# First adjacency loaded in halves on two queues, and its masks and row maxima taken half by half

### What is the reference?

```python
h = einsum('bni,io->bno', x, W)            # 4 heads of 32
e_i, e_j = <h, a[:, :32]>, <h, a[:, 32:]>   # left and right vectors
e = leaky_relu(e_i[:, :, :, None] + e_j[:, :, None, :], 0.2)
e = where(adj > 0, e, -9e15)
attn = softmax(e, axis=-1)
x = layernorm(x + einsum('bhnm,bhmd->bhnd', attn, h))
```

### What was edited?

The second half of the first graph's adjacency is issued on ScalarE's queue, right behind xT of graph 0 and ahead of the left vectors and identity; the first half stays on SyncE's queue. VectorE makes the first mask, the left vectors, the maxima of tile 0 for the first pair of heads, and only then the second mask and the maxima of tile 1. The semaphore that tells of the mask gets a second one beside it for the first half. Nothing else in the order of any engine is changed.

```diff
             sp.dma_start(cst[:, 0:FIRST], consts[:, 0:FIRST]).then_inc(sem("w0_loaded"), 16)
-            for t in range(NT):
-                sp.dma_start(adj_sb[0][:, t, :], adj[0][:, t, :]).then_inc(sem(f"adj_loaded_0_t{t}"), 16)
+            sp.dma_start(adj_sb[0][:, 0, :], adj[0][:, 0, :]).then_inc(sem("adj_loaded_0_t0"), 16)
             load_xT(1)
             load_adj(1)
...
             act.dma_start(xT_sb[0][:], xT[0]).then_inc(sem("xT_loaded_0"), 16)
+            act.dma_start(adj_sb[0][:, 1, :], adj[0][:, 1, :]).then_inc(sem("adj_loaded_0_t1"), 16)
             act.dma_start(cst[:, FIRST:EARLY], consts[:, FIRST:EARLY]).then_inc(sem("ident_loaded"), 16)
             act.dma_start(xT_sb[3][:], xT[3]).then_inc(sem("xT_loaded_3"), 16)
...
+            def first_edges(t):
+                dve.wait_ge(sem(f"adj_loaded_0_t{t}"), 16)
+                dve.tensor_scalar(edge0[0][:, t, :], adj_sb[0][:, t, :], 0.0, NEG, ALU.is_le, ALU.mult)\
+                    .then_inc(sem("l0_edge" if t == NT - 1 else "l0_first_edge"), 1)
...
-            def maxima(a, hp, g):
+            def maxima(a, hp, g, t=None):
                 dve.wait_ge(sem(f"l{a}_spread_p{hp}"), g + 1)
-                dve.wait_ge(sem(f"l{a}_edge"), g + 1)
+                if t == 0:
+                    dve.wait_ge(sem("l0_first_edge"), 1)
+                else:
+                    dve.wait_ge(sem(f"l{a}_edge"), g + 1)
...
-                for t in range(NT):
+                for i in tiles_of(t):
...
-                last.then_inc(sem(f"l{a}_max_p{hp}"), 1)
+                if t != 0:
+                    last.then_inc(sem(f"l{a}_max_p{hp}"), 1)
...
-            extend0(1); edges0(0); extend0(0); maxima(0, 0, 0); maxima(0, 1, 0); edges0(1); floors(0, 0); edges0(2)
+            extend0(1); first_edges(0); extend0(0); maxima(0, 0, 0, t=0); first_edges(1); maxima(0, 0, 0, t=1)
+            maxima(0, 1, 0); edges0(1); floors(0, 0); edges0(2); ...
```

More of the change, by code:

```diff
@@ L879, in normalised @@
                 return last
+            def first_edges(t):
+                dve.wait_ge(sem(f"adj_loaded_0_t{t}"), 16)
+                dve.tensor_scalar(edge0[0][:, t, :], adj_sb[0][:, t, :], 0.0, NEG, ALU.is_le, ALU.mult)\
+                    .then_inc(sem("l0_edge" if t == NT - 1 else "l0_first_edge"), 1)
             def edges0(g):
-                if g == 0:
-                    for t in range(NT):
[L885 to L890, removed]
+                dve.wait_ge(sem(f"adj_loaded_{g}"), 16)
+                dve.tensor_scalar(edge0[g][:], adj_sb[g][:], 0.0, NEG, ALU.is_le, ALU.mult).then_inc(sem("l0_edge"), 1)
             def pads(g):
@@ L909, in edges1 @@
                     .then_inc(sem("l1_edge"), 1)
-            def maxima(a, hp, g):
+            def maxima(a, hp, g, t=None):
                 dve.wait_ge(sem(f"l{a}_spread_p{hp}"), g + 1)
-                dve.wait_ge(sem(f"l{a}_edge"), g + 1)
+                if t == 0:
+                    dve.wait_ge(sem("l0_first_edge"), 1)
+                else:
+                    dve.wait_ge(sem(f"l{a}_edge"), g + 1)
                 src = place[f"spread{a}{hp}", g, None]
-                for t in range(NT):
+                for i in tiles_of(t):
                     for h in range(PAIR):
-                        at = t * HEADS + PAIR * hp + h
+                        at = i * HEADS + PAIR * hp + h
                         last = dve.tensor_tensor_reduce(
-                            out=sc[g][:, hp, t, h, :], in0=(edge0, edge1)[a][g][:, t, :], in1=src[:, h * N:(h + 1) * N],
+                            out=sc[g][:, hp, i, h, :], in0=(edge0, edge1)[a][g][:, i, :], in1=src[:, h * N:(h + 1) * N],
                             scale=1.0, scalar=-3.0e38, op0=ALU.add, op1=ALU.max,
                             accum_out=small[a][g][:, 0, at:at + 1])
-                last.then_inc(sem(f"l{a}_max_p{hp}"), 1)
+                if t != 0:
+                    last.then_inc(sem(f"l{a}_max_p{hp}"), 1)
             def floors(a, g):
@@ L1066, in _ @@
             dve.memset(ones[:], 1.0).then_inc(sem("setup_ones"), 1)
-            extend0(1); edges0(0); extend0(0); maxima(0, 0, 0); maxima(0, 1, 0); edges0(1); floors(0, 0); edges0(2)
-            maxima(0, 1, 1); pads(0); maxima(0, 0, 1); maxima(0, 1, 2); edges1(0); maxima(0, 0, 2); floors(0, 1)
-            pads(1); floors(0, 2); pads(2); extend1(); edges1(1); finish0(0); edges1(2); edges0(3); norm0(0)
-            maxima(0, 0, 3); maxima(0, 1, 3); pads(3); floors(0, 3); edges1(3); maxima(1, 0, 0); maxima(1, 1, 0)
@@ L1071, in _ @@
[L1071 to L1080, removed]
@@ L1081, in _ @@
-            finish3(1); finish3(2); twice_x3(3, t=0); twice_x3(3, t=1); finish3(3, t=0); finish3(3, t=1)
-            norm3_last(3, t=0); norm3_last(3, t=1)
+            extend0(1); first_edges(0); extend0(0); maxima(0, 0, 0, t=0); first_edges(1); maxima(0, 0, 0, t=1)
+            maxima(0, 1, 0); edges0(1); floors(0, 0); edges0(2); maxima(0, 1, 1); pads(0); maxima(0, 0, 1)
+            maxima(0, 1, 2); edges1(0); maxima(0, 0, 2); floors(0, 1); pads(1); floors(0, 2); pads(2); extend1()
+            edges1(1); finish0(0); edges1(2); edges0(3); norm0(0); maxima(0, 0, 3); maxima(0, 1, 3); pads(3)
@@ new lines, in _ @@
+            floors(0, 3); edges1(3); maxima(1, 0, 0); maxima(1, 1, 0); finish0(1); floors(1, 0); norm0(1); finish0(2)
+            maxima(1, 0, 1); norm0(2); maxima(1, 1, 1); floors(1, 1); finish1(0); maxima(1, 1, 2); norm1(0)
+            finish0(3); maxima(1, 0, 2); low_x2T(0); floors(1, 2); finish1(1); norm0(3); low_h1(0); norm1(1); weigh(0)
+            low_x2T(1); scale_conv(0); low_h1(1); low_xconv(0); weigh(1); maxima(1, 1, 3); maxima(1, 0, 3)
+            bias_message(0); floors(1, 3); finish1(2); bias_message(1); scale_conv(1); norm1(2); low_xconv(1)
@@ new lines, in _ @@
+            low_xnmp(0); low_xnmp(1); low_x2T(2); bias_message(2); new_input(0); keep(0); weigh(2); finish1(3)
+            blend(0); new_input(1); norm1(3); low_h1(2); keep(1); low_xnmp(2); blend(1); moments2(0); low_x2T(3)
+            scale_conv(2); norm2(0); low_h1(3); low_xconv(2); twice_x3(0); new_input(2); moments2(1); norm2(1)
+            twice_x3(1); keep(2); blend(2); bias_message(3); weigh(3); moments2(2); low_xnmp(3); scale_conv(3)
+            norm2(2); low_xconv(3); twice_x3(2); new_input(3, t=0); new_input(3, t=1); keep(3); blend(3, t=0)
@@ L1086, in pack @@
+            blend(3, t=1); moments2(3, t=0); moments2(3, t=1); finish3(0); norm2(3, t=0); norm2(3, t=1); finish3(1)
+            finish3(2); twice_x3(3, t=0); twice_x3(3, t=1); finish3(3, t=0); finish3(3, t=1); norm3_last(3, t=0)
+            norm3_last(3, t=1)
 def pack(v):
```

### Where does the old version spend its time?

How to read it: one execution, slowest core, us unless ns; L and a number is a source line. 1 busy time by engine, 2 the same in 40 slices (tenths; PEclk the granted TensorE clock), 3 DMA queues, 4 the chain that set the end, 5 groups by cost and what they waited for, 6 DMA issues and landing times.

```text
span 135.5 us, 3106 instructions; the slowest of 8 cores (133.8 to 135.5 us)
## 1 busy us (share of the span) xinstructions
PE 119.2 (88%) x1044; PEld 104.0 (77%) x1044; DVE 99.0 (73%) x376; ACT 89.1 (66%) x199; POOL 61.8 (46%) x126
## 2 busy tenths in 40 slices
PE   6959799894598698999999999999999999999830
PEld 6849678673367376679987999969999999999620
DVE  0299899999747999998423997204996668778982
ACT  3039999999967875997777486685344355353550
POOL 7600646799999959179400077000024020203451
PEclk9999999999999999999999999999999999999997
DMA  3999963202000000000000000000000000000022
GB/s 73 208 302 320 327 244 99 77 7 77 0 2 0 5 2 0 0 5 0 0 0 5 0 0 0 0 5 0 10 0 0 0 0 0 5 0 0 0 80 77
DMA packets 3759, 6.54 MB, mean 48 GB/s; under 512 B 416, under 2 KB 2592, under 8 KB 3616
## 3 DMA queue, kind: packets, MB, share of 16 engines
q1 hardware_dynamic: 3312, 5.96, 14.1%
q10 hardware_dynamic: 432, 0.39, 1.3%
HBM read 5.83 MB, written 0.52 MB: 47 GB/s over the span
## 4 chain that ended last, share of the span: by engine, by line
PE 58%; DVE 18%; POOL 15%; issue 6%; ACT 1%; POOLq 0%; DVEq 0%
POOL area L778 8%; PE bank_F L368 6%; PE bank_F L374 5%; PE bank_F L369 5%; POOL w_lo L736 5%; DVE area L919 4%; PE bank_H L491 3%; DVE x L877 2%; PE bank_B L288 2%; PE bank_A L369 2%; PE bank_A L368 2%; PE bank_A L374 2%; DVE stat L860 2%; PE bank_E L402 2%; PE bank_A L359 2%
## 5 line engine op out<-in xcount | busy, mean ns | idle before, releaser
L778 POOL TENSOR_SCALAR area<-area,small 128x256 f32<-128x256 f32 x48 | 24.1, 517 | 14.8 <-DVE small L935 13.1
L790 POOL TENSOR_TENSOR stat<-stat,mhalf 128x2 f32<-128x2 f32 (+2 forms) x18 | 14.0, 777 | 34.6 <-DVE stat L867 17.8
L556 ACT ACTIVATE area<-area,he 128x256 f32<-128x256 f32 x64 | 26.9, 502 | 2.3 <-DVE small L919 2.3
L368 PE MATMUL bank_F<-h_hi,w_lo 128*128 128x256 f32 x51 | 13.5, 299 | 0.0
L369 PE MATMUL bank_F<-h_hi,w_hi 128*128 128x256 f32 x51 | 12.6, 282 | 0.0
L877 DVE TENSOR_SCALAR x<-area,stat 128x128 f32<-128x128 f32 x16 | 8.5, 573 | 2.9 <-POOL stat L790 2.9
L736 POOL TENSOR_TENSOR w_lo<-w_raw,w_hi 128x256 fp32r<-128x256 f32 x13 | 9.9, 788 | 0.0
L368 PEld LDWEIGHTS bank_F<-h_hi,w_lo 128*128 128x128 f32 x51 | 9.7, 189 | 0.1
L369 PEld LDWEIGHTS bank_F<-h_hi,w_hi 128*128 128x128 f32 x51 | 9.7, 190 | 0.1
L374 PE MATMUL bank_F<-h_lo,w_hi 128*128 128x256 f32 x51 | 7.7, 294 | 0.0
L374 PEld LDWEIGHTS bank_F<-h_lo,w_hi 128*128 128x128 f32 x51 | 6.6, 189 | 0.1
(11 more groups left out here) (393 smaller groups left out, 387.1 us busy)
## 6 DMA issues: line engine op xcount, KB each, us to landing
w_raw<-in_consts SPq DMA_DIRECT2D x1, 1664.0 KB, 13.2
adjT<-in_adjT SPq DMA_DIRECT2D x4, 256.0 KB, 2.6
adj<-in_adj SPq DMA_DIRECT2D x3, 256.0 KB, 7.1
cst<-in_consts SPq DMA_DIRECT2D x1, 697.0 KB, 9.2
x<-in_x SPq DMA_DIRECT2D x4, 128.0 KB, 9.1
out<-area SPq DMA_DIRECT2D x3, 128.0 KB, 1.8
xT<-in_xT ACTq DMA_DIRECT2D x2, 128.0 KB, 4.5
adj<-in_adj SPq DMA_DIRECT2D x2, 128.0 KB, 5.1
```

The source lines that it names most:

```text
L368: pe.matmul(dst, w_lo[:, column:column + P], hi, start=first, stop=False, skip_group_check=True)
L556: last = act.activation(low[g][:, hp, t, h, :], sc[g][:, hp, t, h, :], ACT.Prelu, bias=he[g][:, t, at:at + 1], alpha=SLOPE)
L778: last = gp.tensor_scalar(low[g][:, hp, t, h, :], low[g][:, hp, t, h, :], 1.0, small[a][g][:, 2, at:at + 1], ALU.mult, ALU.add)
L790: last = gp.tensor_tensor(rstd, var, mhalf[:, 0:kinds * n].rearrange("p (k t) -> p k t", k=kinds), ALU.pow)
```

### What were the times without the change?

| | |
|---|---|
| time, median of 3 runs | 137.47 us (137.26 to 137.59) |
| profiled execution: its time | 137.29 us |
| its span, core 2 (the slowest) | 135.5 us |
| spans of the 8 cores | 133.8 to 135.5 us |
| busy share PE / DVE / ACT / POOL | 88% / 73% / 66% / 46% |
| right vectors and first weights (SP queue, 128 KB) | issued 0.73 us, landed 3.3 us later |
| xT of graph 0 (ScalarE queue, 128 KB) | issued 0.72 us, landed 3.6 us later |
| left vectors and identity (ScalarE queue, 128 KB) | issued 1.16 us |
| xT of graph 3 (ScalarE queue, 128 KB) | issued 1.65 us |

### What was predicted before the run?

The first ten microseconds were taken as bound by loads and VectorE in turn. VectorE's 0.28 us delay would be absorbed and 0.1 us gained at graph 1's projection: 137.47 - 0.1 = 137.4 us, range 136.8 to 138.0 us.

### Did it help?

Run time went up by 0.62%.

| | before | after |
|---|---|---|
| time, median (20 runs each) | 137.61 us | 138.47 us |
| ratio, 95% interval | | 1.0062 (1.0041 to 1.0083) |
| profiled execution: span of the slowest core | 135.5 us (core 2) | 136.5 us (core 5) |
| spans of the 8 cores | 133.8 to 135.5 us | 134.2 to 136.5 us |
| busy PE / DVE / ACT / POOL of that core | 119.2 / 99.0 / 89.1 / 61.8 us | 121.6 / 97.3 / 89.2 / 62.0 us |

The change made the kernel slower by 0.6%, about 0.86 us.

A forecast was written before the change was run, and what follows sets the result against it.

The forecast's parts named there:

- Where the identity would land: ScalarE's load queue: left vectors and identity, now third, land at about 7.15 us instead of 6.56; their multiply starts 0.07 us later.
- The second mask inside the maxima: VectorE, graph 0: the second mask, 0.21 us, now stands inside the row maxima, so these end 0.28 us later in all.
- That the delay would be absorbed: Chain through TensorE, busy 9.79 to 14.85 us: VectorE's idle 0.4 us before 14.88 takes up the 0.28 us.
- What xT of graph 1, a place earlier in its queue, would give back: TensorE's projection of graph 1 starts at about 8.35 instead of 8.48 us, which gives 0.1 us back.
- The strongest way to the other side: Late maxima and floors of graph 0, or a later identity, hold up score transposes: 0.3 to 0.4 us lost, 137.8 us.

### Why was the prediction wrong: a landing read from one core, and a delay of TensorE that it left out?

The prediction was 137.4 us, no measurable change, with a range of 136.8 to 138.0 us. The main cause of the measured outcome, 138.47 against 137.61 us, is that the left vectors and identity, moved from second to third place in ScalarE's load queue, landed later: at 7.45 us instead of 6.04 us, mean over the cores. With them put back into second place and all else as changed, the kernel took 137.30 us (ratio 0.9959, 0.9937 to 0.9981); with them in fourth place it took 141.27 us (1.0245); with the load queues changed and VectorE's order left alone 138.80 us (1.0052).

Point by point:

- *Where the identity would land.* The prediction took the landing of the transfer that had been third in that queue, 7.15 us, and set it against the identity's 6.56 us. Both were read from core 2. There it was too late, if anything (6.84 us measured after, and the left vectors' multiply started 0.11 us earlier than before). But core 2 doesn't stand for the others: the eight cores ranged from 4.96 to 7.17 us with a mean of 6.04, and after the change from 6.84 to 8.44. Before, the left vectors' multiply had followed the second mask directly on all eight cores (0.20 to 0.24 us from start to start); after, it waited for the identity on all eight. So its start moved by 0.68 us on average and by 2.33 us in core 5, not by the forecast 0.07 us. This term of the sum was mis-sized.
- *The second mask inside the maxima.* Forecast at 0.21 us, from the spacing of two instructions in which nothing followed that needs the mask. Inside the maxima it took 0.43 us, since the next maximum reads what the mask writes and waits for it. The floors moved by 1.11 us where the left vectors moved by 0.68 us; the difference is 0.43 us. Of this 0.25 us reached the first transpose: before, it started 0.49 to 0.88 us after the floors' second operation, kept back by TensorE's own work; after the change it followed by 0.31 us on all cores. With the loads left alone this cost nothing at the end: the changed order alone took 137.37 us, one instruction alone 137.40 us.
- *That the delay would be absorbed.* This is the step that failed outright. The prediction took the chain to lead through TensorE, the projections to be held by graph 1's xT alone, and an idle 0.4 us of VectorE at 14.9 us, a wait for TensorE, to take up what VectorE lost. It left out that TensorE is delayed by the same transfer: graph 0's projection waits for all eight extra columns of the weights, the left ones included. It started 0.57 us later, the first transposes 0.82 us later, and at 123 us GpSimd was still 0.72 us late. The idle time was also less than it looked: 0.44 us in core 2, from which it was read, but 0.22 us on average over the cores. In the changed kernel it was gone on all eight, and so it took up a part: the instruction behind it started 0.85 us late, where the floors were 1.11 us late. In core 2, where the left vectors were not late, it did take up the whole delay: the floors were 0.33 us late there, this instruction started at 14.79 us as against 14.88. With the load queues changed alone, where VectorE and TensorE are late by the same cause, VectorE still idled there for 0.18 us or more on every core, and nothing was taken up.
- *What xT of graph 1, a place earlier in its queue, would give back.* Forecast 0.1 us, measured none on average. Only in core 2 had TensorE waited for it; in the seven others the projection of graph 1 already followed that of graph 0 within 0.46 to 0.54 us. In core 2 it did start 0.26 us earlier; over all cores the two projections were 0.57 and 0.58 us late.
- *The strongest way to the other side.* The prediction named it rightly, the identity later than its new place suggests, holding up the transposes, but priced it at 0.3 to 0.4 us. It was 0.82 us at the transposes, averaged over the cores.
- *What nobody had counted.* The change adds one semaphore instruction to VectorE's stream, and with it an idle time of 0.30 us near 131 us, for which the profile names no releaser, vanished on all cores. One such instruction alone made the kernel before 0.41% faster (0.9959, 0.9935 to 0.9983). The change would otherwise have been slower still.

The account by the timelines, mean over the cores: +0.57 us for the late projection, +0.25 us for the mask, -0.37 us at the tail, together +0.45 us, against +0.35 us measured at the last normalisation; 0.10 us come back between the transposes and 123 us, at a place that wasn't looked for. The time, +0.86 us, is that of the slowest core of each run. In the timed runs the mean core is 0.48 us above that of the kernel before in its later runs (135.39 against 134.91 us), the slowest 0.76 us (136.53 against 135.77 us). So the spread between cores grew too. A single late core can be hit twice, by the wait and then by the clock: with the queues alone, core 2 had its projection 0.93 us late, was granted 1.2 GHz at 12 to 14 us, and had its first transposes 2.08 us late.

The Trainium skill, "DMA: Bandwidth & Descriptors", section "Issuing engines are not separate DMA queues", says that transfers started by different engines run on the same 16 DMA engines and interleave. The trace agrees in that the packets of both queues took time of the same 16 engines at once: in core 5 after, over the first 9 us, 48.1% of it for SyncE's queue and 20.6% for ScalarE's. It doesn't show that these engines were full all the time the identity waited: from 8 to 14 us their share stood at 0.95 to 1.07 in core 2 before and at 0.99 to 1.01 in core 5 after, but from 4 to 8 us it was 0.96 and 0.74. What the masks gained (in core 5 the first one was made at 4.38 us and then not needed until 9.05 us) the identity lost.

### What carries over to other kernels?

When loads are the limit, moving one forward moves another back: give the early places to what most of the work waits for, here 128 KB that gate both a multiply on VectorE and TensorE's projections, and not to what one instruction waits for. Read a landing on all cores before a sum rests on it, since the range between cores (2.2 us here) was larger than the whole forecast effect. An idle time of the engine that you delay is slack only if the engine it waits for isn't delayed by the same thing, and only as far as it is there on every core.

### What did the runs show of the hardware that was not expected?

- One more semaphore instruction on VectorE, at 3 us where it stood idle anyway, removed an idle time of 0.30 us near 131 us on all 8 cores (the instructions around it start 0.08 us apart instead of 0.45) and 0.4% of the time. All eight kernels fit: the kernel before and the one with the queues alone lack the instruction and show the idle time, the other six have it and don't (the profiles count 3106 instructions in the two and 3107 in the six). Why the idle time depends on the number of instructions ahead of it wasn't tried.
- A wait of TensorE early in the kernel could cost clock on top. With the identity in fourth place, five of the eight cores were granted 0.50 of full speed, 1.2 GHz, for a time between 8 and 18 us, and the first transposes came 2.77 us later (mean) for a landing that was 1.89 us later. The length of the wait alone doesn't say which core is hit: in those five TensorE had been idle for 2.42 to 3.88 us, in the three that kept 1.00 for 1.70 to 2.37 us; with the load queues changed alone, core 2 was hit after 2.07 us, and in the changed kernel core 5 was not after 2.09 us. The Trainium skill, "TensorE: Matmul & The Clock Gate", section "What's actually happening", says that the throttled state is the default and that activity releases it. The trace agrees as to the idle stretch, with 0.50 granted after it in those cores; that the state is the default isn't seen here, since 1.00 was granted from the start of the span. Much later, from 36 to 40 us, seven of the eight cores were granted 0.50 to 0.67 both before and after the change, so that this second fall is no effect of it.
- The same 128 KB transfer, issued at the same 1.16 us in the same place of its queue, landed between 4.96 and 7.17 us in the eight cores of one execution. The mean over the cores repeats much better: 6.04, 6.15, 6.00 and 6.06 us in the four kernels that have it in second place, 7.45, 7.41 and 7.45 us in the three that have it in third, 9.34 us in fourth. One place of 128 KB was worth 1.3 to 1.9 us of landing.
